# A mixture-of-experts layer on eight cores: first chunk's router and side loads put behind the first down product, weights loaded in one go

**Profiler page.** One profiled execution on the slowest core, in us unless ns is written; L12 is line 12 of the kernel. 1 busy time (PEld: TensorE's weight loads), 2 busy tenths in 40 slices (PEclk: granted clock), 3 DMA queues, 4 the chain that ended last, 5 costly groups with the idle time before them and its releaser, 6 DMA issues.

```text
span 1839.1 us, 27743 instructions; the slowest of 8 cores (1794.9 to 1839.1 us)
## 1 busy us (share of the span) xinstructions
PE 1746.3 (95%) x10042; PEld 968.8 (53%) x10042; DVE 592.7 (32%) x1389; ACT 722.7 (39%) x1271; POOL 443.7 (24%) x450
## 2 busy tenths in 40 slices
PE   4899999999999999999999999998979999999996
PEld 2344444443444444444444666665656666666663
DVE  4145343243423433434311232232222233222332
ACT  2321411312213122132130566664646665656652
POOL 2001112011011111110120254423324443335321
PEclk9999999999999999999999999999989999999998
DMA  9994486787595777865818897698979988999763
GB/s 212 195 172 84 86 126 134 115 118 124 99 145 127 96 134 127 142 122 92 160 39 274 203 146 137 140 158 169 202 131 148 143 151 208 249 131 161 146 168 64
DMA packets 174309, 265.71 MB, mean 144 GB/s; under 512 B 121520, under 2 KB 121904, under 8 KB 170448
## 3 DMA queue, kind: packets, MB, share of 16 engines
q0 software_dynamic: 52112, 180.33, 52.0%
q1 hardware_dynamic: 121488, 82.60, 25.7%
q10 hardware_dynamic: 576, 1.02, 0.2%
HBM read 418.47 MB, written 102.24 MB: 283 GB/s over the span
## 4 chain that ended last, share of the span: by engine, by line
PE 72%; DMA 18%; issue 4%; DVE 2%; POOL 1%; another core or an unknown queue 1%; ACT 1%; DVEq 0%; POOLq 0%; ACTq 0%; SPq 0%
PE ps L386 23%; PE ps L392 18%; PE ps L478 15%; PE ps L495 14%; DMA y<-big,reps 5%; DMA y<-xin,reps 3%; DMA big<-ws,reps 3%; DMA big<-fW 3%; PE ps L313 2%; DMA y<-yb 2%; DMA yb<-x 2%; POOL r1buf L1170 0%; POOL big L1137 0%; DMA y<-yb,reps 0%
## 5 line engine op out<-in xcount | busy, mean ns | idle before, releaser
L386 PE MATMUL ps<-big 128*128 128x512 bf16 x2024 | 448.2, 384 | 20.2 <-DMA big<-fW 6.7
L392 PE MATMUL ps<-big 128*128 128x512 bf16 x2048 | 447.9, 379 | 1.1 <-ACT big L565 1.1
L495 PE MATMUL ps<-big 128*128 128x512 bf16 x1776 | 392.6, 381 | 20.8 <-DMA big<-ws,reps 19.6
L478 PE MATMUL ps<-big 128*128 128x256 bf16 x3552 | 396.4, 274 | 5.9 <-ACT big L589 4.2
L478 PEld LDWEIGHTS ps<-big 128*128 128x128 bf16 x3552 | 348.6, 98 | 55.7 <-issue 6.9
L589 ACT ACTIVATE big<-ps,bb,big 128x256 bf16<-128x256 f32 x576 | 280.5, 574 | 200.7 <-PE ps L478 186.8
L386 PEld LDWEIGHTS ps<-big 128*128 128x128 bf16 x2024 | 199.2, 99 | 264.8 <-issue 34.4
L565 ACT ACTIVATE big<-ps,csts 128x512 bf16<-128x512 f32 x256 | 174.8, 687 | 398.8 <-PE ps L386 376.3
L392 PEld LDWEIGHTS ps<-big 128*128 128x128 bf16 x2048 | 198.5, 98 | 236.4 <-issue 2.0
L495 PEld LDWEIGHTS ps<-big 128*128 128x128 bf16 x1776 | 174.2, 98 | 226.0 <-issue 26.5
L589 ACT ACTIVATE big<-ps,bb,reps 128x256 bf16<-128x256 f32 x312 | 151.1, 575 | 108.3 <-PE ps L478 107.2
(11 more groups left out here) (129 smaller groups left out, 699.9 us busy)
## 6 DMA issues: line engine op xcount, KB each, us to landing
ws<-eW POOLq DMA_DIRECT2D x96, 384.0 KB, 9.8
yb<-x SPq DMA_DIRECT2D x34, 512.0 KB, 10.1
y<-yb SPq DMA_DIRECT2D x32, 512.0 KB, 5.7
big<-fW POOLq DMA_DIRECT2D x14, 1024.0 KB, 79.0
xin<-x SPq DMA_DIRECT2D x26, 512.0 KB, 13.1
xs<-xn SPq DMA_DIRECT2D x12, 256.0 KB
xs<-hgG SPq DMA_DIRECT2D x12, 256.0 KB
big<-fW POOLq DMA_DIRECT2D x4, 512.0 KB, 44.7
```

Source lines behind the costliest of these rows:

```text
L386: mm = t.matmul(UPB[n % 3][:, :], big[:, O_W1 + f * 1024 + k * 128:O_W1 + f * 1024 + (k + 1) * 128], big[:, xo + k * 512:xo + (k + 1) * 51 ...
L392: return t.matmul(dn_bank(hn)[:, :], big[:, O_H + f * 512 + i * 128:O_H + f * 512 + (i + 1) * 128], big[:, O_W2 + f * 1024 + h * 512:O_W2 ...
L478: mm = t.matmul(EB[q][:, j * 256:(j + 1) * 256], big[:, w + f * 1024 + k * 128:w + f * 1024 + (k + 1) * 128], big[:, x0 + k * 256:x0 + (k ...
L495: mm = t.matmul(ED[h][:, :], big[:, h0 + f * 256 + i * 128:h0 + f * 256 + (i + 1) * 128], big[:, w + f * 1024 + h * 512:w + f * 1024 + (h ...
```

**Starting point.**

| what | before |
|---|---|
| median of 3 runs | 1876.6 us (1853.41 to 2047.46) |
| profiled execution, its own time | 1841.33 us |
| its span on the slowest core | 1839.1 us |
| spans of the eight cores | 1794.9 to 1839.1 us |
| TensorE busy (x10042) | 1746.3 us, 95% |
| VectorE / ScalarE / GpSimd busy | 592.7 / 722.7 / 443.7 us |
| TensorE idle in 0 to 120 us of the span | 33.4 us |
| TensorE's granted clock in 40 to 60 and 60 to 90 us | 0.85 and 0.89 of full speed |
| share of the DMA engines' time in 20 to 120 us | 1.01 to 1.03 |
| load of one x tile, `xin<-x` (512 KB) | 13.1 us to landing |
| statistics of 128x512 on VectorE | 689 ns |

**Computes.**

```python
def router_and_experts(xf):                # xf = layernorm(x), rows of 1024
    h = xf @ r1_w + r1_b                   # 512
    h = gelu(layernorm(h) * ln_g + ln_b)
    logits = (h @ r2_w + r2_b) / temp + route_bias
    p = softmax(logits)                    # 6 experts
    top_v, top_i = top_k(p, 2)             # two experts for each row
    probs = zeros_like(p).at[rows, top_i].set(top_v)
    hh = einsum('nd,edf->enf', xf, W1) + b1          # f = 1536
    act = where(even expert, gelu(hh), silu(hh))
    eo = einsum('enf,efd->end', act, W2) + b2
    return einsum('ne,end->nd', probs, eo)

def ffn(xf):                               # dense: 1024 -> 4096 -> 1024
    return relu(xf @ fW1 + fb1) @ fW2 + fb2

xn = layernorm(x)
out = x + router_and_experts(xn) + ffn(xn)
```

**Change tried.**

- The loads of chunk 1's x leave the stream of the dense weights: two tiles are loaded when the third load of second-layer weights has landed, two when the last but one has. GpSimd issues the 18 weight loads with only the bias `fb2` between them, and the router weights after them.
- The rows of chunk 0 are not stored to `xs` at the start. They are loaded and normalized again in the last chunk (`g %= 32`) and stored then. The first two x tiles lie in `yb` and serve there as the residual.
- The router of chunk 0 is started behind the first down product and goes on in `up(1)`. The router of chunk 1 starts at the head of `down(1)`, that of chunk 2 at its sixth half tile (`ROUTE`).
- Router rows that were turned are put back into the tiles that they came from, not into the area of x.
- The transfer that turns gathered x of block b waits for five up tiles more than before (`turn_xg`).

```diff
+ROUTE = {1: {(0, 0): ("h", 1), (2, 0): ("t", 1, 0), (2, 16): ("t", 1, 1), (3, 0): ("l", 1), (4, 16): ("r", 1),
+             (5, 0): ("h", 2), (6, 16): ("t", 2, 0), (7, 0): ("t", 2, 1), (7, 16): ("l", 2)}}
+for c in range(2, NCH - 1):
+    ROUTE[c] = {(0, 0): ("h", c + 1), (2, 0): ("t", c + 1, 0), (3, 0): ("t", c + 1, 1), (4, 0): ("l", c + 1),
+                (7, 0): ("r", c + 1)}
...
             def up(c):
...
-                    if c == 0 and f in (14, 16, 18, 20):
-                        turn_x(4 + (f - 14) // 2)
-                    if c == 0 and f == 24:
-                        for i in range(4):
-                            router_h(0, i)
...
-                    if c == 1 and f == 12:
-                        ranks(1)
+                    if c == 1 and f == 8:
+                        turn_hg(0, 0)
+                    if c == 1 and f == 11:
+                        turn_hg(0, 1)
+                    if c == 1 and f == 13:
+                        logits(0)
+                    if c == 1 and f == 21:
+                        ranks(0)
+                    if c == 2 and f == 6:
+                        ranks(2)
...
             def down_first():
                 for f in range(NF):
-                    if f == 3:
-                        turn_hg(0, 0)
-                    if f == 5:
-                        turn_hg(0, 1)
-                    if f == 8:
-                        logits(0)
-                    if f == 17:
-                        ranks(0)
-                    if f == 20:
-                        router_h(1, 0)
-                        router_h(1, 1)
-                    if f == 23:
-                        router_h(1, 2)
-                        router_h(1, 3)
+                    if f == 18:
+                        turn_x(4)
+                        turn_x(5)
...
                     if hn == 7:
-                        turn_hg(1, 0)
-                        turn_hg(1, 1)
+                        turn_x(6)
+                        turn_x(7)
...
-                logits(1)
+                for i in range(4):
+                    router_h(0, i)
...
# ScalarE, up(c)
-                    if c == 0 and f == 24:
-                        a.wait_ge(d_xs0, 80)
...
+                    if c == 1 and f in (6, 9):
+                        for i in range(2):
+                            r_gelu_tile(0, 2 * (f // 9) + i)
+                    if c == 1 and f in (8, 11):
+                        hg_evict_pair(0, f // 9)
+                    if c == 1 and f == 15:
+                        r_exp(0)
+                    if c == 2 and f == 1:
+                        r_exp(2)
...
# VectorE
-            for c in range(1, NCH):
+            for c in range(2, NCH):
                 r = c + 1
...
-                    slots(c)
-                    if r < NCH:
-                        first_pass_x(r)
+                slots(c)
+                first_pass_x(r)
...
# SyncE
             def x_rows(g):
+                g %= 32
                 return dx_[g * 128:(g + 1) * 128, :]
...
             def turn_xg(b):
                 sp.wait_ge(g_xg[b % 2], 32 * (b // 2 + 1))
                 if b >= NXT:
-                    sp.wait_ge(e_up, 6 * (b - NXT + 1))
+                    sp.wait_ge(e_up, 6 * (b - NXT + 1) + 5)
...
-            for i in range(4):
-                sp.wait_ge(v_xn, i + 1)
-                sp.dma_start(xs[i * 128:(i + 1) * 128, :], xn0(i)).then_inc(d_xs0, 16)
...
-            load_res(0)
-            load_res(1)
+            sp.wait_ge(d_w2[2], 16)
+            sp.dma_start(xraw(4), x_rows(4)).then_inc(d_x1[0], 16)
+            sp.dma_start(xraw(5), x_rows(5)).then_inc(d_x1[1], 16)
+            store_xn(4)
+            store_xn(5)
+            sp.wait_ge(d_w2[len(W2G) - 2], 16)
+            sp.wait_ge(v_xn, 4)
+            sp.dma_start(xraw(6), x_rows(6)).then_inc(d_x1[2], 16)
+            sp.dma_start(xraw(7), x_rows(7)).then_inc(d_x1[3], 16)
+            sp.dma_start(rep[:, :], dRep[:, :]).then_inc(d_rp, 16)
...
# GpSimd
             for gi, (f0, n) in enumerate(W1G):
                 get_ffn(O_W1, dF1, f0, n, d_w1[gi])
-                if f0 == 4:
-                    for i in range(4):
-                        g.dma_start(xraw(4 + i), dx_[(4 + i) * 128:(5 + i) * 128, :]).then_inc(d_x1[i], 16)
-                if f0 == 16:
-                    g.dma_start(r1buf[:, :].rearrange("p (a b) -> p a b", b=2048),
-                                dR1[:, :].rearrange("p (a b) -> p a b", b=2048)).then_inc(d_r, 16)
-                    g.dma_start(r2buf[:, :], dR2[:, :]).then_inc(d_r, 16)
             for gi, (f0, n) in enumerate(W2G):
                 if gi == 7:
                     g.dma_start(fb2[:, :], dFb2[:, :]).then_inc(d_fb, 16)
-                    g.wait_ge(v_xn, 8)
                 get_ffn(O_W2, dF2, f0, n, d_w2[gi])
+            g.dma_start(r1buf[:, :].rearrange("p (a b) -> p a b", b=2048),
+                        dR1[:, :].rearrange("p (a b) -> p a b", b=2048)).then_inc(d_r, 16)
+            g.dma_start(r2buf[:, :], dR2[:, :]).then_inc(d_r, 16)
...
             g.wait_ge(d_tb[1], 512)
+            g.wait_ge(d_xs[0], xs_count(34))
+            g.wait_ge(d_xs[1], xs_count(35))
             g.indirect_dma_start(tb, None, tabA[:, :].rearrange("(a b) c -> a (b c)", b=128),
```

More of the change, by code:

```diff
@@ L227, in xraw @@
             if g < 4 or g >= 8:
-                b = yb if g in (2, 3) else xin
+                b = yb if g < 2 else xin
                 return b[:, (g % 2) * D:(g % 2 + 1) * D]
-            return big[:, O_X1 + (g - 4) * 2048:O_X1 + (g - 3) * 2048].bitcast(F32)
+            if g < 6:
+                return big[:, O_X1 + (g - 4) * 2048:O_X1 + (g - 3) * 2048].bitcast(F32)
+            return xin[:, (g % 2) * D:(g % 2 + 1) * D]
         def xn0(g):
@@ L240, in hgv, with px_bank, hg_bank, xs_count @@
             return (hgG if i < 2 else xn)[:, (i % 2) * HR:(i % 2 + 1) * HR]
-        def rh_bank(r, i):
-            return (PB[7], PB[3], PB[4], PB[5])[i] if r == 0 else RH[i % 2]
+        def px_bank(g):
+            return RH[g % 2] if g >= 4 else PB[3 + g]
+        def hg_bank(r, p):
+            return PB[5] if r == 0 and p == 1 else RH[p]
+        def xs_count(g):
+            return 16 * ((g - 4) // 2 + 1)
         def turned(ps):
@@ L273, in turn_x @@
                 t.wait_ge(v_xn, g + 1)
-                if 4 <= g < 8:
-                    t.wait_ge(a_pe, g - 3)
-                ps = turned(PB[3 + g % 4])
+                if g == 5:
+                    t.wait_ge(a_h, NF)
+                elif g >= 6:
+                    t.wait_ge(a_pe, g - 1)
+                ps = turned(px_bank(g))
                 for k in range(KD):
@@ L283, in turn_hg @@
                 t.wait_ge(v_he, 4 * r + 4)
-                t.wait_ge(a_h, NF * max(r, 1))
+                if r == 0 and p == 1:
+                    t.wait_ge(v_y, 3)
+                elif r == 1:
+                    t.wait_ge(a_h, 2 * NF)
                 for i in (2 * p, 2 * p + 1):
@@ L287, in turn_hg @@
                         o = (i % 2) * HR + k * 128
-                        mm = t.transpose(turned(RH[p])[:, o:o + 128], hgv(i)[:, k * 128:(k + 1) * 128], idB[:, 0:128])
+                        mm = t.transpose(turned(hg_bank(r, p))[:, o:o + 128], hgv(i)[:, k * 128:(k + 1) * 128], idB[:, 0:128])
                 mm.then_inc(s_hx, 1)
@@ L298, in router_h @@
                 xo = xt0(r)
-                if r == 0:
-                    if i == 0:
+                xt_ready(r, i)
+                if i == 0:
+                    if r == 0:
                         t.wait_ge(d_r, 32)
+                        t.wait_ge(a_pe, 7)
                     else:
[L303 to L306, removed]
                         t.wait_ge(v_rk, r)
[L308 to L311, removed]
+                if i == 1:
+                    if r == 0:
+                        t.wait_ge(a_pe, 8)
+                    elif r == 2:
+                        t.wait_ge(a_ht, 4)
+                    else:
+                        t.wait_ge(a_h, NF * max(r, 2))
+                if i >= 2:
+                    t.wait_ge(v_he, 4 * r + i - 1)
                 for k in range(KD):
-                    mm = t.matmul(rh_bank(r, i)[:, :], big[:, xo + k * 512 + i * 128:xo + k * 512 + (i + 1) * 128],
+                    mm = t.matmul(RH[i % 2][:, :], big[:, xo + k * 512 + i * 128:xo + k * 512 + (i + 1) * 128],
                                   r1buf[:, k * HR:(k + 1) * HR], start=(k == 0), stop=(k == KD - 1))
@@ L375, in up @@
                             xt_ready(c, i)
-                        t.wait_ge(v_he, 4 * min(c + 1, NCH))
+                        t.wait_ge(v_he, 4 * min(c + 1 if c > 1 else 1, NCH))
                         if c == 1:
                             t.wait_ge(v_y, 6)
+                    if c == 1 and f == 2:
+                        t.wait_ge(v_he, 4)
                     if n >= 3:
                         t.wait_ge(a_h, n - 2)
-                    if c == 1 and f == 12:
```

(167 more changed lines are left out.)

52 lines of the change are left out of this document (12 added, 40 removed).

**Estimate beforehand.** The first 176 us were taken as bound by full DMA engines, TensorE following weight arrival. 15.1 - 3 - 3 = 9 us off the profiled 1841; expected 1852 us, in 1828 to 1885.

**Outcome.** Run time went up by 2.0%.

The changed kernel takes 1889.16 us in the median of 4 runs (1879.54 to 1920.79). Against the kernel before the ratio is 1.0205, with a 95% interval of 1.0139 to 1.027: slower, by about 2%; whether by more than 2% the interval leaves open. (The median of the kernel before is 1962.03 us in this comparison, as it holds disturbed executions that the ratio leaves out.) The profiled execution took 1889.72 us and its span is 1887.3 us, on core 7; before they were 1841.33 and 1839.1 us.

The account below looks back on a forecast made before the run.

Parts of the forecast that it names:

- both waits for weights: In the first 176 us, TensorE's 8.4 and 6.7 us waits for first-layer weights were to vanish, 15.1 us.
- an earlier start of chunk 1 by some 27 us: At chunk 1's start: moved router work postpones about 12 us of this gain, and 15 us stay.
- the 3 us allowed for router gates: In chunk 1's up product, ScalarE's router gelus stand between its evictions; cost 3 us.
- the slack: Last chunk: VectorE's 26.54 us wait for the table, used up by normalizing chunk 0 again; up product stops some 3 us.
- the later wait of the transfers that turn gathered x: In each block, shifting this to the fifth up tile moves transfers by under 2 us; given nothing.
- The strongest way to the other side: Table indices 10 us late, chunk 0's router delaying ScalarE and chunk 1's product another 15 us: 1887 us.
- 9 us off 1841: Whole kernel: 15.1 - 3 - 3 = 9 us saved from the profiled execution's 1841, 0.5%.

**Why the prediction was wrong.**

The forecast was 1852 us, 0.5% faster; measured were 1889.16 us and a ratio of 1.0205 (1.0139 to 1.027). The main cause: two of the reordered routers wait behind loads. In its in-order program VectorE stands at the loads of x tiles 10 and 11 ahead of the router of chunk 1, and at residual loads ahead of the router of chunk 2; TensorE stands with it, and the stretch from the first up matmul of chunk 1 to that of chunk 2 takes 174 us instead of 120. Two moves in VectorE's program alone, with nothing changed on SyncE or GpSimd, bring it to 136 us, of which 10 us are router work that the change moved into it, and the kernel to a ratio of 0.9924 (0.9851 to 0.9997): the first half of chunk 2's normalization goes ahead of the top-2 choice of chunk 0, and the router of chunk 2 ahead of the residual additions. Alone, the first took the kernel to a ratio of 1.0047 and the second to 1.0114.

The steps of the prediction, one by one:

- That both waits for weights go, 15.1 us, was right. They are gone, with 3.3 us of others new, and the first down product starts at 78.9 us instead of 107.2 in the median core.
- That of an earlier start of chunk 1 by some 27 us about 12 are only postponed and 15 stay was wrong. The first down product starts 28 us earlier, and of these only 16 reach the up product of chunk 1. TensorE waits 7.0 us for chunk 1's x, whose load was put behind the weights, and 4.5 us for the first evictions of router rows. The up product of chunk 2 is the first point where both kernels have done the same router matmuls; with the two moves on VectorE it starts at 293 us instead of 297, so 4 us stay and not 15. The estimate took a removed wait for a gain and did not ask what the delayed x load would hold.
- The main step that failed is the 3 us allowed for router gates, placed at ScalarE's gelus in the up product of chunk 1; it was wrong in place and in size. There TensorE waited 1.8 and 0.5 us. The loss was at the next two routers: 23 us in the stage that ends with the router of chunk 1, 31 us in the down product behind it. Of these 54 us 10 are router work that TensorE now does there, and 38 went with the two moves. I counted TensorE's router work (3.45 us a piece) and not the path on VectorE and SyncE from one router to the next: two rounds of x loads through the same buffer, and a store and a load of 24 and 26 us under the casts. The load of x tile 11, too, took 19.6 us on core 7, and 6.6 once it was issued 13 us earlier, ahead of GpSimd's scatter of slots; what made it so long was not tested.
- The clock made it dearer. With the stalls, TensorE's granted clock was 0.88 in 162 to 345 us of core 7, and 0.98 to 1.00 in the same stages with both moves. Right behind a stall of 2.44 us 8 router matmuls took 3.56 us (0.45 each), with none before them 16 took 3.62 (0.23 each): the two levels, 1.2 and 2.4 GHz.
- That normalizing chunk 0 again uses up the slack, at a cost of 3 us, was right in kind and too small. From slots to indices it took 38.4 us on core 7 after and 14.4 on core 0 before, so 24 more where I had 28. On six of the eight cores the slack was used up and TensorE waited 1.3 to 7.5 us for the table. The last up product took 63.3 us instead of 55.5. On the two longest cores TensorE waited there not for the table but for ScalarE, 6.6 and 1.9 us. With both moves the stretch took 64.9 us, and with the table asked for later as well 56.3 us.
- That the later wait of the transfers that turn gathered x gives nothing was not contradicted: the expert stage took 803.9 us after and 807.1 before, and with that wait put back, beside the two moves, 808.6 against 804.4.
- The strongest way to the other side named 1887 us, close to the time measured, but by another path (indices 10 us late and 15 us at the router of chunk 0), so that it came near is luck.
- The sums do not fit together: 9 us off 1841 is 1832, the 1852 of the forecast starts from some 1861 that it does not derive, and the 1887 starts from the median of 1876.6.

Whether the casts or the order is to blame for the second down product has two answers. With the casts of chunk 1 moved away the stage took 69.2 us, with the order changed and the casts left 66.3, with neither 87.3 (79.1 in another run with this stage as it was). The Trainium skill, page "DMA: Bandwidth & Descriptors", section "Queues, rings and completion order", says that each DMA engine takes turns between its queues, a packet at a time. The numbers fit it, as SyncE's 512 KB transfers fell from up to 26 us to under 4 us once GpSimd's casts were away; the turns themselves no run here shows.

**What to carry to other kernels.**

When a block of work is moved between stages, follow its operands on every engine and queue, not its cost on the bottleneck engine: which buffer it shares with the next load, and what stands ahead of it in each in-order program. A wait for a load may stand in a vector engine's program only behind whatever the matmul engine needs next; one such move was worth 13 to 21 us here, another 10 to 18. A gate that is moved later can hold up a queue that seems unrelated, so look at what the queue holds behind it.

**What the runs showed of the hardware.**

A 512 KB load or store on SyncE's queue took 3 to 4 us where the DMA engines were busy for 0.25 of the time, and up to 26 us beside a stream of 384 KB casts from GpSimd, seven times as long. Without casts, a 512 KB load that SyncE issued up to 2 us behind the start of eight small scatters from GpSimd took 10 to 21 us, and 6 to 9 us when it was issued 2.7 to 4.6 us ahead of them; SyncE's own transfers ran at the same time, and the two were not told apart. Behind stalls of 11.19 and 8.14 us the next 16 router matmuls took 6.46 and 5.10 us instead of 3.62, so each of these stalls cost 1.5 to 2.8 us more than it shows as idle time.
